# A four-layer graph network on one core: the row-sum sweep in parts of 256 rows, with the loads of the row groups interleaved

**Profile.** How to read it: one execution, slowest core, us unless ns; L and a number is a source line. 1 busy time by engine, 2 the same in 40 slices (tenths; PEclk the granted TensorE clock), 3 DMA queues, 4 the chain that set the end, 5 groups by cost and what they waited for, 6 DMA issues and landing times.

```text
span 1168.0 us, 12067 instructions
## 1 busy us (share of the span) xinstructions
PE 1060.4 (91%) x4608; PEld 840.4 (72%) x4608; DVE 835.8 (72%) x816; ACT 685.1 (59%) x799; POOL 62.7 (5%) x28
## 2 busy tenths in 40 slices
PE   3097989898999899899999999999999999999996
PEld 1085878677788677667676778877788878887885
DVE  5587767479775787754567877867846774478996
ACT  2645764584443666643737676756745673377773
POOL 0101101100110100100100100101000100001000
PEclk9597989899999999899999999999999999999999
DMA  9979778676545586664455889987957995588984
GB/s 387 421 297 368 271 307 316 257 282 253 216 171 190 216 339 255 239 246 145 153 207 208 296 318 341 343 295 254 339 209 276 330 350 209 192 300 319 369 308 180
DMA packets 44984, 320.40 MB, mean 274 GB/s; under 512 B 5120, under 2 KB 5376, under 8 KB 6528
## 3 DMA queue, kind: packets, MB, share of 16 engines
q1 hardware_dynamic: 44928, 319.64, 73.4%
HBM read 317.53 MB, written 2.10 MB: 274 GB/s over the span
## 4 chain that ended last, share of the span: by engine, by line
issue 75%; PE 14%; DMA 4%; DVE 3%; ACT 2%; POOL 1%; SPq 0%; POOLq 0%; ACTq 0%; DVEq 0%
PE acc L1058 7%; DMA raw<-a_cols 4%; PE acc L1083 4%; DVE a_low L921 1%; ACT a_high L656 1%; PE E L1069 1%; ACT raw L641 1%; PE E L1075 1%; POOL rstd L518 1%; DMA raw<-a_rows 1%; PE E L987 1%; DVE ybuf L929 1%; PE E L949 1%; PE E L973 0%; DVE stats L673 0%
## 5 line engine op out<-in xcount | busy, mean ns | idle before, releaser
L921 DVE TENSOR_TENSOR a_low<-raw,a_high 128x2048 fp32r<-128x2048 f32 x260 | 591.6, 2289 | 234.5 <-ACT a_high L656 145.6
L656 ACT CAST a_high<-raw 128x2048 fp32r<-128x2048 f32 x196 | 373.1, 1914 | 193.5 <-PE acc L1083 136.2
L1058 PE MATMUL acc<-a_high,h_high 128*128 128x512 f32 x1280 | 411.1, 403 | 59.1 <-ACT a_high L656 39.6
L1058 PE MATMUL acc<-a_high,h_low 128*128 128x512 f32 x1280 | 401.3, 395 | 0.0
L1083 PE MATMUL acc<-a_low,h_high 128*128 128x512 f32 x1280 | 340.8, 395 | 15.7 <-DVE a_low L921 15.6
L1058 PEld LDWEIGHTS acc<-a_high,h_high 128*128 128x128 f32 x1280 | 239.8, 191 | 119.6 <-ACT a_high L656 43.3
L1083 PEld LDWEIGHTS acc<-a_low,h_high 128*128 128x128 f32 x1280 | 239.7, 189 | 78.4 <-DVE a_low L921 28.6
L1058 PEld LDWEIGHTS acc<-a_high,h_low 128*128 128x128 f32 x1280 | 244.4, 191 | 52.9
L651 ACT ACTIVATE a_high<-raw 128x1024 fp32r<-128x1024 f32 x128 | 134.2, 1052 | 64.4 <-PE acc L1083 60.5
L518 POOL TENSOR_TENSOR rstd<-veps,mhalf 128x8 f32<-128x8 f32 x16 | 51.2, 3201 | 898.0 <-DVE veps L682 898.0
L641 ACT ACTIVATE raw<-raw 128x1024 f32<-128x1024 f32 x38 | 39.9, 1051 | 40.6 <-DMA raw<-a_cols 40.6
(11 more groups left out here) (93 smaller groups left out, 476.6 us busy)
## 6 DMA issues: line engine op xcount, KB each, us to landing
raw<-a_rows SPq DMA_DIRECT2D x196, 1024.0 KB, 5.8
raw<-a_cols SPq DMA_DIRECT2D x96, 1024.0 KB, 5.6
held<-a_rows SPq DMA_DIRECT2D x8, 1024.0 KB, 6.9
x<-x_in SPq DMA_DIRECT2D x4, 512.0 KB, 8.6
out<-x SPq DMA_DIRECT2D x4, 512.0 KB, 7.8
par<-params SPq DMA_DIRECT2D x1, 707.5 KB, 8.9
brow<-rows SPq DMA_DIRECT2D x2, 64.0 KB, 8.4
alpha_col<-alpha SPq DMA_DIRECT2D x1, 0.5 KB, 9.4
```

Of the source, the lines that this page charges most:

```text
L656: nc.scalar.copy(a_high[:, s % SPLIT, :], landed_in(unit)).then_inc(act_unit, 1)
L921: nc.vector.tensor_tensor(a_low[:, s % SPLIT, :], new, a_high[:, s % SPLIT, :].bitcast(F32), ALU.subtract).then_inc(dve_unit, 1)
L1058: nc.tensor.matmul(acc[:, r.bank, bass.ts(c, BANK)], part[:, b, :], a_high[:, slot, column(jb, c)], start=unit == r.first and jb == 0 and ...
```

**Old kernel.**

| | before |
|---|---|
| median of three runs | 1171.27 us |
| profiled execution, its own time | 1169.78 us |
| its span | 1168.0 us |
| TensorE busy | 1060.4 us (91%), 4608 matmuls |
| VectorE busy | 835.8 us (72%) |
| ScalarE busy | 685.1 us (59%) |
| GpSimd busy | 62.7 us (5%) |
| DMA | 320.40 MB, mean 274 GB/s |
| VectorE busy in the first 220 us | 146.15 us (sum of eleven stretches of 20 us) |

**Computes.**

```python
h = maximum(norm(x), 0)
d = (adj + I).sum(axis=1) ** -0.5                 # row degrees of the whole matrix
x = x + (d[:, None] * (adj + I) * d[None, :]) @ h @ W0.T + b0                     # L0
h = maximum(norm(x), 0)
x = x + gru(relu((adj @ h) @ W_msg.T + b_msg), h)                                 # L1
h = maximum(norm(x), 0)
x = x + (adj / adj.sum(1)) @ h @ W_in + (adj.T / adj.T.sum(1)) @ h @ W_out        # L2, L2T
h = maximum(norm(x), 0)
x = x + relu(inv_deg * (a * adj + (1 - a) * I) @ h @ W3.T + b3)                   # L3
```

**Modification.** The sweep has a new order, in which the loads of the four row groups are interleaved. Row groups 0 and 1 are treated in parts of 256 rows, group 2 in two parts of 512, group 3 in one part: eleven parts, each with its row sums, degree, power and h. Normalising and weighting become one pass: ScalarE computes relu(x * norm_scale + norm_shift), with norm_scale = ((var + eps) * degree) ** -0.5 and norm_shift = -mean * norm_scale, both from GpSimd. Only group 0 is folded and held; group 1's diagonal block is summed in the sweep as an S or V unit and is loaded again for L0 in a visit of its own behind it. The fold is one 128x1024 sum and eight matmuls with one column, no longer four or eight of 512 columns. Loads of the sweep may also use the held slots while these are free.

```diff
-SWEEP_ORDER = ("0F 0F 0F 0F " + "0S 0V " * 6
-               + "1S 1V 1S 0D 10 0D 1V 10 0D 10 0D 10 1F 1F 1F 1F 1S 1V 1S 1V "
-               + "20 2S 20 2V 20 20 2S 1D 21 1D 2S 21 1D 21 1D 21 2S 2V 2S 2V "
-               + "30 30 30 30 31 3S 31 31 31 32 32 32 32 3S 3S 3S ")
+SWEEP_ORDER = ("0F 0V 0F 0F 0F 10 0V 0S 0V 0S 0S 0S 0V 0V 0D 10 0D 1S 1S 0S 0S 0V 0D 0D 1S 10 10 20 20 1S 20 1S 1V 30 1S 30 1V 2S 21 1S 21 1V 1V 20 21 2V 1S 30 30 2V 21 31 2V 2S 2V 31 31 32 31 2S 2V 32 32 3V 3S 3S 32 3S")
+PARTS = ([(g, [k]) for g in range(2) for k in range(VU)] + [(2, [0, 1]), (2, [2, 3])] + [(3, [0, 1, 2, 3])])
...
-    rest = {i: [(j, k) for j in range(i + ("%dF" % i in SWEEP_ORDER), NG) for k in range(VU)] for i in range(NG)}
+    rest = {i: [(j, k) for k in range(VU) for j in range(first_summed(i), NG)] for i in range(NG)}
...
-    out += [(2, 2, [L0], "cols"), (3, 3, [L0], "cols"), (2, 3, [L0], "cols"), (1, 2, [L0], "cols"),
-            (1, 3, [L0, L1], "cols"), (0, 3, [L0, L1], "cols"), (0, 2, [L0, L1], "cols"), (0, 1, [L0, L1], "cols")]
-
-    out += [(3, 2, [L1], "cols"), (2, 1, [L1], "cols"), (0, 0, [L1], "cols"), (2, 3, [L1], ""), (1, 1, [L1], "cols"),
-            (1, 2, [L1], ""), (1, 0, [L1], "cols"), (2, 2, [L1], ""), (2, 0, [L1, L2], "cols"),
+    out += [(2, 2, [L0], "cols"), (3, 3, [L0], "cols"), (2, 3, [L0], "cols"),
+            (1, 1, [L0], "cols"), (1, 3, [L0, L1], "cols"), (1, 2, [L0, L1], "cols"),
+            (0, 3, [L0, L1], "cols"), (0, 2, [L0, L1], "cols"), (0, 1, [L0, L1], "cols")]
+
+    out += [(3, 2, [L1], "cols"), (2, 1, [L1], "cols"), (0, 0, [L1], "cols"), (2, 3, [L1], ""), (1, 1, [L1], ""),
+            (1, 0, [L1], "cols"), (2, 2, [L1], ""), (2, 0, [L1, L2], "cols"),
...
+            kept = [LOADS[u][4] == SUMS_ON["F"] and u == used[s] for s, u in enumerate(used) if s >= RAW and u >= 0]
+            spare = unit < SWEEP - VU and len(kept) == HELD
+            free = list(range(RAW)) + [RAW + i for i in range(HELD) if spare and not kept[i]]
+            out.append(min(free, key=lambda s: used[s]))
...
+            for n, (g, _) in enumerate(PARTS):
+                pool.wait_ge(part_ready, n + 1)
+                nc.gpsimd.tensor_tensor(norm_scale[:, part(n)], spread[:, part(n)], mhalf[:, part(n)], ALU.pow)\
+                    .then_inc(part_power, 1)
+                pool.wait_ge(part_power, n + 1)
+                nc.gpsimd.tensor_tensor(norm_shift[:, part(n)], minus_mean[:, part(n)], norm_scale[:, part(n)], ALU.mult)\
+                    .then_inc(part_scaled, 1)
...
+            def part_heads(n):
+
+                g, ks = PARTS[n]
+                act.wait_ge(part_scaled, n + 1)
+                wait(act, part_done, FIRST_PART[g])
...
+                    last = nc.scalar.activation(tn[:, bass.ts(b, F)], x[:, i, :], ACT.Relu,
+                                                scale=norm_scale[:, i:i + 1], bias=norm_shift[:, i:i + 1])
...
+            def part_steps(n, unit):
...
+                if unit == PART_SUM[n]:
+                    dve.wait_ge(act_summed, SUMS_ENDED[n][SUMS_ON["S"]])
+                    dve.wait_ge(dve_summed, SUMS_ENDED[n][SUMS_ON["V"]])
+                    nc.vector.tensor_reduce(rsum[:, mine], rpart[:, mine, first_summed(g):NG], AX.X, ALU.add)\
+                        .then_inc(part_summed, 1)
...
+                if unit == PART_SUM[n] + PART_LOW_AT[n]:
+                    dve.wait_ge(part_high, n + 1)
...
             def fold_rows(g):
...
-                for c in range(CH):
-                    for jb in range(JB):
-                        last = nc.tensor.matmul(bank(row_bank(g) + c), ones[:, :],
-                                                ybuf[:, jb * GC + c * BANK:jb * GC + (c + 1) * BANK],
-                                                start=alone and jb == 0, stop=ends and jb == JB - 1)
+                for b in range(GB):
+                    last = nc.tensor.matmul(row_sums(g)[:, b:b + 1], fold[:, bass.ts(b, P)], ones[:, 0:1],
+                                            start=True, stop=True)
...
                 for r in mine:
-                    if k == 0:
+                    if r.p == L0 and (k == 0 or unit < SWEEP):
+                        pe.wait_ge(part_done, (PART_OF[j, k] if unit < SWEEP else LAST_PART[j]) + 1)
+                    elif r.p != L0 and k == 0:
                         pe.wait_ge(h_ready, NORM_OF[LAYER[r.p], j] + 1)
```

More of the change, by code:

```diff
@@ L50, in sweep @@
         elif what == "D":
-            out.append((i, i, kept[i].pop(0), [L0], ""))
+            out.append((i, i, kept[i].pop(0), [L0], "held"))
         elif what in SUMS_ON:
@@ L92 @@
 COLUMNS_DONE = 1 + max(unit for unit, load in enumerate(LOADS) if load[4] == "cols")
-ROW_END = [1 + max(u for u in range(SWEEP) if LOADS[u][0] == g and LOADS[u][4].startswith("rows"))
-           for g in range(NG)]
+PART_OF = {(g, k): n for n, (g, ks) in enumerate(PARTS) for k in ks}
+SUMMED = [[u for u in range(SWEEP) if LOADS[u][0] == g and LOADS[u][2] in ks and LOADS[u][4] in (SUMS_ON["S"], SUMS_ON["V"])]
+          for g, ks in PARTS]
+PART_END = [1 + max(us) for us in SUMMED]
+FIRST_PART = [min(n for n, (g, _) in enumerate(PARTS) if g == i) for i in range(NG)]
+LAST_PART = [max(n for n, (g, _) in enumerate(PARTS) if g == i) for i in range(NG)]
+assert PART_END == sorted(PART_END)
 SHARED = [[u for u in range(SWEEP) if LOADS[u][0] == g and LOADS[u][4] == "rows"] for g in range(NG)]
 FOLDS = [[u for u in range(SWEEP) if LOADS[u][0] == g and LOADS[u][4] == SUMS_ON["F"]] for g in range(NG)]
-BY_MATMUL_ENDS = [1 + max(SHARED[g] + FOLDS[g]) for g in range(NG)]
-SUMS_ENDED = [{how: sum(load[4] == how for load in LOADS[:ROW_END[g]]) for how in SUMS_ON.values()}
-              for g in range(NG)]
+SHARED_END = [1 + max(us, default=-1) for us in SHARED]
+assert SHARED_END[1:] == sorted(SHARED_END[1:])
+SUMS_ENDED = [{how: sum(load[4] == how for load in LOADS[:end]) for how in SUMS_ON.values()} for end in PART_END]
 def slots():
-    out, turn = [], 0
+    out, used = [], [-1] * (RAW + HELD)
     for unit, (g, j, k, products, sums) in enumerate(LOADS):
@@ L110, in slots @@
             out.append(RAW + k)
-        elif unit < SWEEP and products and not sums:
+        elif sums == "held":
             out.append(out[LOADS.index((g, j, k, [], SUMS_ON["F"]))])
         else:
-            out.append(turn % RAW)
-            turn += 1
+            kept = [LOADS[u][4] == SUMS_ON["F"] and u == used[s] for s, u in enumerate(used) if s >= RAW and u >= 0]
+            spare = unit < SWEEP - VU and len(kept) == HELD
+            free = list(range(RAW)) + [RAW + i for i in range(HELD) if spare and not kept[i]]
+            out.append(min(free, key=lambda s: used[s]))
+        used[out[-1]] = unit
     return out
 SLOT = slots()
-LOADED = [unit for unit in range(UNITS) if not (unit < SWEEP and LOADS[unit][3] and not LOADS[unit][4])]
+LOADED = [unit for unit in range(UNITS) if LOADS[unit][4] != "held"]
 def landings(unit):
@@ L135, in same_kind_before @@
     return sum(load[4] == LOADS[unit][4] for load in LOADS[:unit])
-PASS_ENDS = [SWEEP] + [SWEEP + VU * visits for visits in (8, 20, len(VISITS) - 10, len(VISITS))]
+PASS_ENDS = [SWEEP] + [SWEEP + VU * visits for visits in (9, 20, len(VISITS) - 10, len(VISITS))]
 SAVED_AFTER = {(L1, 3, 2)}
@@ L194 @@
 DVE_NEW_AT, DVE_MIX_AT = (6, 9), (8, 11)
[L196 to L200, removed]
+ROW_STATS_AT = (-1, 2, 0, -3)
+ROW_COPY_AT = (17, 3, 2, 0)
+ROW_SPREAD_AT = (1, 1, 1, 0)
+ROW_BASE_AT = (6, 6, 5, 4)
+PART_SUM_AT = [3, 0, 1, 0, 2, 2, 0, 0, 0, 0, 0]
+PART_HIGH_AT = [1, 1, 4, 2, 4, 4, 1, 3, 2, 3, 3]
+PART_LOW_AT = [2, 2, 2, 1, 0, 3, 3, 2, 2, 2, 2]
+ROW_BASE = [max(PART_END[FIRST_PART[g]] - 1, SHARED_END[g] + ROW_BASE_AT[g]) for g in range(NG)]
+PART_SUM = [max(PART_END[n] + PART_SUM_AT[n], ROW_BASE[g]) for n, (g, _) in enumerate(PARTS)]
+for _at in ([0] * len(PARTS), PART_HIGH_AT, PART_LOW_AT):
+    assert sorted(range(len(PARTS)), key=lambda n: (PART_SUM[n] + _at[n], n)) == list(range(len(PARTS)))
+BIAS_AT = [SWEEP + at for at in (26, 24, 8, 10)]
+X_AFTER = (7, 1, 35, 38)
+PARAMS_AFTER = 60
 SPAN = {L0: 4, L1: 11, L2: 4, L2T: 4, L3: 4}
@@ L238 @@
 NORM = (L0, L1, L2)
-NORM_OF = {(0, g): g for g in range(NG)}
+NORM_OF = {}
 for _e in EPILOGUES:
     if _e.p in NORM:
-        NORM_OF[LAYER[_e.p] + 1, _e.g] = NG + before(_e, NORM)
+        NORM_OF[LAYER[_e.p] + 1, _e.g] = before(_e, NORM)
 SPLIT_NO = {}
@@ L322, in build_gnn @@
         rrow = work[0:1, GC:2 * GC]
+        fold = ybuf[:, 0:GC]
         msgT = y
@@ L343, in build_gnn @@
         shift = sb("shift", [P, GB])
-        mhalf = sb("mhalf", [P, GB])
-        dplus = sb("dplus", [P, GB])
-        dgrp = sb("dgrp", [P, GB])
+        mhalf = sb("mhalf", [P, NB])
+        row_base = sb("row_base", [P, NB])
+        dplus = sb("dplus", [P, NB])
+        spread = sb("spread", [P, NB])
+        minus_mean = sb("minus_mean", [P, NB])
+        norm_scale = sb("norm_scale", [P, NB])
```

(150 more changed lines are left out.)

13 lines of the change are left out of this document (2 added, 11 removed).

**Effect.** New time over old: 0.9685, so faster.

The kernel after takes 1134.2 us, median of four runs (1131.83 to 1134.51), against 1170.91 us for the kernel before in the same comparison. The ratio is 0.9685, with a 95% interval of 0.9661 to 0.971: 36.7 us less.

The account below looks back on a forecast made before the run. The loads were taken to bound the sweep, with TensorE's 122 us fitting under them. Sweep 27 us earlier, 11 us paid back by the diagonal visit, 4 us saved behind: net 20 us, 1171 to 1151 us, range 1134 to 1169 us.

Parts of the forecast that it names:

- TensorE is starved in the sweep, not loaded: Sweep: TensorE idles 31.57 us before its first product at 57.28 us, waiting for a whole row group's degrees, power and h.
- First product near 35 us: Start of the sweep: with h of 256 rows ready after three row-sum loads, first products start near 35 us, not 57.28.
- The loads set the end: End of the sweep: 69 MB of loads take 163 us at 424 GB/s; with allowances matmuls end at 190 us, 27 earlier.
- 20 us for slots handed back late: Sweep: allowance of 20 us for stretches where VectorE and ScalarE hand slots back late.
- 7 us for the last unit: End of the sweep: allowance of 7 us for the last unit, within the 190 us.
- Four diagonal units paid later, 11 us: Visit behind the sweep: group 1's four diagonal units, moved out of the sweep, pay back 4 x 2.8 = 11 us.
- 4 us from the last group's shorter work: Behind the sweep, TensorE busy 14.47 of 20 us: shorter work for the last group may save 4 us.
- The sum: Whole kernel: the sweep's earlier end, the diagonal visit and the last group's work net 20 us, 1171 to 1151 us.
- The way to the other side: Sweep: eleven part chains stall in-order engines some 4 us each, 44 us, giving about 1184 us; chance of slower 0.09.

**Why the prediction was right, and which terms of its sum were not.**

The forecast was 1151 us with a range of 1134 to 1169 us, and 1134.2 us lies at its very edge: the direction and the main mechanism held, the size was nearly missed.

**Main cause.** The sweep has two kinds of units. A row-sum unit costs the loads about 2.5 us (1.05 MB at 422 GB/s) and TensorE nothing; a product unit of 20 matmuls costs the same load and 4.63 us of TensorE. Before, they came in long runs of one kind, so DMA and TensorE were mostly idle in turns: from 20 to 60 us the loads ran at a share of 1.01 and TensorE was busy 7.12 of 40 us, from 60 to 80 us TensorE was busy throughout and the loads ran at 0.66. The change mixes them, and gives the loads up to eight slots to run ahead in. With both, the DMA engines run full from 20 to 160 us (share 1.01, 420 GB/s; 0.85 and 338 GB/s before) while TensorE is busy 118.27 of these 140 us (97.65 before), and the last row-sum matmul of the sweep starts 40.7 us earlier. Parts with the old order and eight slots took 1169.05 us, whole groups with the old order and eight slots 1166.46 us, the new order with four slots 1155.8 us, and the whole change 1134.2 us: with eight slots the interleaved order, and the parts that allow it, are worth 32 to 35 us; the slots are worth 21.6 us with it. The two are not added, because each brings more with the other: the new order with four slots was worth 15 us, and eight slots with the old order, the one-pass normalise and the one-column fold included, 4 us.

**TensorE is starved in the sweep, not loaded: right.** It was idle for 31.57 us before its first product at 57.28 us, and the change brought that to 17.56 us, at 40.96 us. The reason given, that units wait for the degrees of their whole row group, is half of it: with the sums by parts but the old order of the loads the first product started at 57.59 us, held by its place behind the row-sum units.

**First product near 35 us: 6 us too early.** The degree of the first part, multiplied with its variance, was ready at 31.22 us and the two GpSimd steps were done at 32.3 us, but ScalarE, which takes its work in order, reached this part's heads only at 37.80 us, behind row sums. The early start mattered by itself: with group 0 as one part of 1024 rows the first product came 18.2 us later, TensorE was busy all of the 100 us from 60 us on, and the kernel took 1145.22 us, 11.0 us more.

**The loads set the end, 163 us of them plus 20 us for slots handed back late and 7 us for the last unit, so 190 us: the step that was mis-sized.** The last row-sum matmul starts at 175.5 us, and the product matmuls behind it end at about 176.8 us, not 190. The 7 us for the last unit were right: ScalarE split the last product unit of the sweep as soon as its load had landed, and its matmuls ended 6.9 us later.

```profile
169.95 1.90 ACT L712 CAST a_high<-raw 128x2048 fp32r<-128x2048 f32 x1 [0.28 <-DMA raw<-a_rows]
```

So of the 20 us allowed for late slots only about 7 were needed (169.95 against 163 us). They were borrowed from the kernel before, where slots did come back late; but the change lets sweep loads land in the four held slots too, and that was not counted. With the sweep's loads kept to four slots the kernel took 21.6 us more (1155.8 us), its loads ran at a share of 0.78 from 60 to 100 us, and its last row-sum matmul started at 201.4 us. That the loads alone set the end is too simple as well: between its first product and 176.8 us TensorE was busy 130.50 of 135.84 us, so the sweep after is close to both limits.

**Four diagonal units paid later, 11 us: right.** Between the second and the third projection of L0 the kernel after has 96 more matmuls, and takes 21.4 us more (kernel before first, columns as in the stretches above):

```profile
282.10:328.41 46.31, 43.80 (x205) 36.32 (x204) 37.55 (x62) 20.04 (x36) 3.64 (x1) 1.00 0.62 226
```

```profile
237.75:305.44 67.69, 66.28 (x301) 55.04 (x300) 47.12 (x67) 28.04 (x50) 3.65 (x1) 0.99 0.60 215
```

Of the 96, 48 are the diagonal units and so 10.7 us (an estimate, half of the 21.4 us); the other 48 are L1 products that were only moved ahead. From the first projection to the end the lead of the kernel after over the kernel before falls from 45.2 to 36.0 us, 9.2 us. In the kernel before, moving these units and dropping the fold of group 1 made no difference (1170.46 us, ratio 0.9995): without its fold matmuls TensorE idled 12.78 us for the next product unit instead. The 16.0 us of TensorE busy time that the change saves are therefore no explanation by themselves.

**4 us from the last group's shorter work: the size came by luck, the reason did not hold.** From the last row-sum matmul to the first projection the kernel before took 48.15 us and the kernel after 43.66 us, 4.5 us less. But whole groups in the old order, which have the same shorter work for the last group, took 52.16 us for this stretch, and the new order with four slots 42.68 us:

```profile
216.20:264.35 48.15, 39.54 (x163) 31.41 (x161) 34.11 (x23) 34.50 (x66) 3.65 (x1) 0.89 0.66 249
```

```profile
199.80:251.96 52.16, 39.45 (x163) 31.30 (x162) 35.32 (x25) 35.15 (x66) 5.49 (x3) 0.87 0.63 230
```

```profile
175.50:219.16 43.66, 37.47 (x162) 30.21 (x161) 35.47 (x25) 32.69 (x62) 6.23 (x3) 0.92 0.77 291
```

(Before, whole groups in the old order, after.) The gain goes with the order of the loads; no run isolates what in the order brings it.

**The sum.** With measured terms it is 40.7 + 4.5 - 9.2 = 36.0 us, with the forecast ones 27 + 4 - 11 = 20 us. The forecast of 1151 us was 17 us too high, of which nearly 14 are the end of the sweep.

**The way to the other side, 44 us of stalls by the eleven part chains: not in the time.** Such waits exist: ScalarE waited 11.1 us in four places for GpSimd's product, and VectorE 17.5 us in six for ScalarE's high part; with loads grouped as before, eleven parts took about 3 us more than four whole groups. With eight slots filled ahead of them the engines seem to make such waits good; that is argued, not shown.

The Trainium skill says it in "Perfetto Trace Analysis", section "Optimization Strategy": where a kernel has several regimes with different most-contended engines, "performance may be improved by interleaving those regimes". The traces agree (DMA share 0.80 with TensorE at 450 matmuls in 120 us before, 1.00 with 516 after). With four slots the same interleaving brought 15 us of the 36.7.

**What to carry to other kernels.**

When two kinds of work on one stream of loads have different limits, look at the shares by stretch: where one engine's full stretches are another's empty ones, mix the kinds rather than make either cheaper. Count the buffers along with the order, since a buffer that product work holds is one that the loads can't fill; a slot that is kept for later use is a buffer for as long as it is empty. In this kernel, cutting a dependency into smaller parts was worth what the new order made of it, and nothing while the work it freed was still loaded at its old place.

**What the runs showed of the hardware that had not been expected.**

The same GpSimd power on 128x2 took either 0.70 or 2.75 us. GpSimd's timeline of the kernel after:

```profile
36.07 0.70 POOL L567 TENSOR_TENSOR norm_scale<-spread,mhalf 128x2 f32<-128x2 f32 x1 [3.78 <-DVE spread L886]
...
46.09 2.75 POOL L567 TENSOR_TENSOR norm_scale<-spread,mhalf 128x2 f32<-128x2 f32 x1 [9.04 <-DVE spread L886]
48.91 0.20 POOL L570 TENSOR_TENSOR norm_shift<-minus_mean,norm_scale 128x2 f32<-128x2 f32 x1
```

Of the eight of this size two were long, and the next instruction starts only behind the long one, so it is not an artefact of the record's end alone. Spans on GpSimd are rough in this profile, and no run isolates the cause.

After 17.56 us of idle TensorE began its products at half pace: the first eight start 0.45 us apart on average (from 40.96 us, the ninth at 44.52 us), and from 45.51 us on 0.23 us apart. The kernel before did the same after 31.57 us of idle (57.28 us, the ninth at 60.86 us). There the profile shows the lower of TensorE's two clock levels (1.2 and 2.4 GHz) for it, a granted clock of 0.50; in the kernel after it shows 1.00 for the same pace (before first):

```profile
57.20:60.80 3.60, 3.52 (x8) 2.81 (x9) 3.47 (x2) 3.60 (x3) 0.00 (x0) 0.50 1.00 416
```

```profile
40.90:44.50 3.60, 3.54 (x8) 2.81 (x9) 3.60 (x3) 2.56 (x2) 0.00 (x0) 1.00 1.03 428
```

So the pace of the matmuls has to be read beside the granted clock; why the two differ here stays open. Further on in the kernel after the record does show a lower clock: behind 3.33 us of idle, from 60.90 to 65.30 us, the granted clock was 0.61. The granted clock over 60 to 180 us was 0.91 before and 0.99 after; that fewer such restarts are a part of the gain is likely, and no run isolates it.

One core held 418 to 422 GB/s from HBM in every 20 us from 20 to 160 us. The Trainium skill states, in "HBM Reference", section "Specifications (TRN2)", about 425 GB/s for a core that streams alone; the trace agrees.
